# A macaron transformer block on eight cores: the entry in token halves with the power on GpSimd, and the router's exponentials moved ahead of every silu

### What is the reference?

```python
def ffn(x, w_router, w_gating, w_gate, w_up, w_down):     # 8 experts, all of them used, F = 512
    router_probs = softmax(x @ w_router)                   # [tokens, 8]
    gate_weights = softmax(x @ w_gating / 0.1)
    h = silu(x @ w_gate[e]) * (x @ w_up[e])                # per expert e
    cw = router_probs * gate_weights
    cw = cw / (sum(cw) + 1e-9)
    return sum over e of cw[:, e] * (h @ w_down[e])

x = x + 0.5 * ffn(layernorm(x))
x = x + attention(layernorm(x))    # 16 heads of 8, causal, with a bias from Pluecker lines
x = x + 0.5 * ffn(layernorm(x))    # same weights; layernorm is (x - mean) / sqrt(var + 1e-5)
```

### What was edited?

First layer: both halves of the tokens are loaded from SyncE's queue, and ScalarE's queue starts with the router's weights. The variance is taken by halves, the reciprocal square root is one GpSimd power for each half instead of eight small VectorE operations, and the four tiles are scaled after that. ScalarE splits the tokens before it rounds the first expert's weights. Both layers: the router's product waits for `xt_lo` only at its third matmul and writes bank 5; the first gate product waits for the weights' parts one at a time; the exponentials follow the logits directly, ahead of every silu, and the load of the silu table is placed right behind them. ScalarE's first table is that of the exponential; at the end of the attention no silu table is loaded. The numbers of `keep_clock` matmuls change at five places.

```diff
         def _(sp):
-            load_tokens(sp, 0)
+            for half in range(2):
+                load_tokens(sp, half)
...
+            def roots(half, var_done, done):
+                pair = slice(2 * half, 2 * half + 2)
+                pool.wait_ge(var_done, half + 1)
+                nc.gpsimd.tensor_tensor(norm.rstd[:, pair], norm.var[:, pair], root_power[:, pair], ALU.pow).then_inc(done, 1)
+            for half in range(2):
+                roots(half, first_var_in, first_rooted)
             pool.wait_ge(wr_ld, 32)
...
+            low_weights(1, 0)
             low_weights(0, 2)
-            for i in range(PARTS):
-                low_weights(1, i)
+            low_weights(1, 1)
+            low_weights(1, 2)
             experts(0)
...
         def _(act):
-            load_tokens(act, 1)
             act.wait_ge(wr_zero, 1)
             act.dma_start(wr_raw[:, 0:NE], w_router).then_inc(wr_ld, 16)
             act.dma_start(wr_raw[:, NE:NR], w_gating).then_inc(wr_ld, 16)
             act.wait_ge(tiny_set, 1)
-            nc.scalar.activation(tiny[:], tiny[:], ACT.Silu)
+            nc.scalar.activation(tiny[:], tiny[:], ACT.Exp)
...
             def experts(layer):
                 first = NE * layer
+                take_logits(layer)
+                if layer == 0:
+                    high_weights(1, 0)
+                exponentials(layer)
+                nc.scalar.activation(tiny[:], tiny[:], ACT.Silu)
                 for n in range(first, first + NE):
                     for f in range(FC):
-                        if third_chunk(n, f):
-                            high_part(n, 0)
-                            high_part(n, 1)
-                            exponentials(layer)
                         silu(n, f)
-                        if (n, f) > (first, 2):
+                        if (n, f) == (0, 1):
+                            high_weights(0, 2)
+                        if (n, f) > (first, 0):
                             high_part(*divmod(n * FC + f - 1, FC))
...
-            high_weights(0, 0)
             start_sum(0)
-            high_xt(0)
+            high_xt(0, 0)
+            high_xt(0, 1)
+            high_weights(0, 0)
             high_weights(0, 1)
-            high_weights(0, 2)
-            take_logits(0)
             experts(0)
...
                 exponential(p, g)
-            nc.scalar.activation(tiny[:], tiny[:], ACT.Silu)
             act.wait_ge(pv_done, NG + 1)
...
-            high_xt(2)
-            take_logits(1)
+            for half in range(2):
+                high_xt(2, half)
             start_sum(1)
             experts(1)
...
# VectorE
-            for t in range(NT):
-                if t % 2 == 0:
-                    dve.wait_ge(x_ld[t // 2], 16)
-                last = stats(t)
-            link(last)
-            normalise()
+            for half in range(2):
+                dve.wait_ge(x_ld[half], 16)
+                for t in (2 * half, 2 * half + 1):
+                    last = stats(t)
+                link(last)
+                variance(half, first_var_in)
+            for half in range(2):
+                dve.wait_ge(first_rooted, half + 1)
+                for t in (2 * half, 2 * half + 1):
+                    scale_tokens(t)
...
             def experts(layer):
                 first, final = NE * layer, NE * (layer + 1) - 1
+                shift_logits(layer)
+                softmaxes(layer)
+                expert_weights()
                 for n in range(first, final + 1):
                     for f in range(FC):
-                        if third_chunk(n, f):
-                            low_part(n, 1)
-                            softmaxes(layer)
-                            expert_weights()
...
# TensorE
             def router(layer):
+                pe.wait_ge(wr_done, 2)
+                pe.wait_ge(xt_hi_done, 2 * (2 * layer + 1))
+                nc.tensor.matmul(LT, wr_hi[:], xt_hi[:], start=True, stop=False)
+                nc.tensor.matmul(LT, wr_lo[:], xt_hi[:], start=False, stop=False)
                 pe.wait_ge(xt_lo_done, 2 * (2 * layer + 1))
-                pe.wait_ge(wr_done, 2)
-                product(LT, wr_hi[:], wr_lo[:], xt_hi[:], xt_lo[:], True, True).then_inc(logit_mm, 1)
+                nc.tensor.matmul(LT, wr_hi[:], xt_lo[:], start=False, stop=True).then_inc(logit_mm, 1)
...
+                    if q == 0:
+                        pe.wait_ge(w_part_hi, i + 1)
+                        nc.tensor.matmul(dst, w_hi[:, 0, w], xt_hi[:], start=True, stop=False)
+                        nc.tensor.matmul(dst, w_hi[:, 0, w], xt_lo[:], start=False, stop=False)
+                        pe.wait_ge(first_low, i + 1)
+                        last = nc.tensor.matmul(dst, w_lo[:, 0, w], xt_hi[:], start=False, stop=True)
...
             pe.wait_ge(idle_set, 1)
-            keep_clock(14)
+            keep_clock(5)
...
             turn_tokens(x_ld, (16, 16))
-            keep_clock(5)
+            keep_clock(2)
             turn(0)
-            keep_clock(5)
+            keep_clock(3)
             experts(0)
...
-            keep_clock(18, 6)
+            keep_clock(21, 6)
...
                     row_logits(s, i // 2, i % 2)
+                    if (s, i) == (0, 3):
+                        keep_clock(4, 7)
```

More of the change, by code:

```diff
@@ L23 @@
 EPS = 1e-5
-RSQRT_MAGIC = float(0x5F3759DF)
 CORES = 8
@@ L147, in macaron_block @@
         x_ld = [sem(f"x_ld{i}") for i in range(2)]
-        first_ld = [sem(f"first_ld{i}") for i in range(PARTS)]
+        first_ld = [sem(f"first_ld{i}") for i in range(2 * PARTS)]
         w_ld = [sem(f"w_ld{s}") for s in range(RAWS)]
@@ L199, in macaron_block @@
         qk_in = sem("qk_in")
+        first_var_in = sem("first_var_in")
+        first_rooted = sem("first_rooted")
         var_in = sem("var_in")
@@ L245, in macaron_block @@
         XC = [psum[:, b, 0:2 * P] for b in (2, 3)]
-        LT = psum[:, 7, :]
+        LT = psum[:, 5, :]
         LG = psum[:, 6, 0:NT * NR]
@@ L275, in split_after @@
                 return None
-            return {0: 0, 1: 1, 3: 2}.get(f)
+            return ({1: 1, 3: 2} if n == 0 else {0: 0, 1: 1, 3: 2}).get(f)
         def low_count(n, i):
-            return PARTS * (fresh(n) - 1) - 1 + i
+            return max(2, PARTS * (fresh(n) - 1) - 1 + i)
         def high_count(n, i):
-            return PARTS * (fresh(n) - 1) + i + 1
+            return {(0, 2): 4, (1, 0): 3}.get((n, i), PARTS * (fresh(n) - 1) + i + 1)
         def raw(n, cols):
@@ L365, in _ @@
         def _(sp):
-            load_tokens(sp, 0)
+            for half in range(2):
+                load_tokens(sp, half)
             def load_expert(n):
                 e, load = EXPERTS[n], fresh(n) - 1
-                done = [w_ld[load % RAWS]] * PARTS if n else first_ld
+                done = [w_ld[load % RAWS]] * PARTS if n > 1 else first_ld[PARTS * n:PARTS * (n + 1)]
                 sp.dma_start(raw(n, part(0)), w_gate[e]).then_inc(done[0], 16)
@@ L390, in load_later @@
                     sp.wait_ge(first_low, 2)
-                sp.wait_ge(w_low, low_count(n, PARTS - 1) - PARTS * RAWS)
+                sp.wait_ge(w_low, max(2, low_count(n, PARTS - 1) - PARTS * RAWS))
                 load_expert(n)
@@ L573, in _ @@
             for half in range(2):
-                pair = slice(2 * half, 2 * half + 2)
-                pool.wait_ge(var2_in, half + 1)
-                nc.gpsimd.tensor_tensor(norm.rstd[:, pair], norm.var[:, pair], root_power[:, pair], ALU.pow).then_inc(rooted2, 1)
+                roots(half, var2_in, rooted2)
             experts(1)
@@ L586, in _, with high_xt @@
             act.wait_ge(tiny_set, 1)
-            nc.scalar.activation(tiny[:], tiny[:], ACT.Silu)
[L589 to L592, removed]
+            nc.scalar.activation(tiny[:], tiny[:], ACT.Exp)
+            def high_xt(j, half):
+                act.wait_ge(xt_tr, 2 * j + half + 1)
+                nc.scalar.copy(xt_hi[:, HALVES[half]], (XC if j == 1 else XT)[half]).then_inc(xt_hi_done, 1)
             def take_logits(layer):
@@ L648, in high_weights @@
                 load = fresh(n) - 1
-                if load == 0:
-                    act.wait_ge(first_ld[i], 16)
+                if load < 2:
+                    act.wait_ge(first_ld[PARTS * load + i], 16)
                 else:
-                    act.wait_ge(w_ld[load % RAWS], 16 * PARTS * (load // RAWS + (load % RAWS > 0)))
+                    act.wait_ge(w_ld[load % RAWS], 16 * PARTS * (load // RAWS + (load % RAWS > 1)))
                 if i == PARTS - 1 and n >= 2:
@@ L659, in start_sum @@
                 nc.scalar.copy(f_acc, psum[:, 4, :]).then_inc(acc_set, 1)
+            start_sum(0)
+            high_xt(0, 0)
+            high_xt(0, 1)
             high_weights(0, 0)
-            start_sum(0)
-            high_xt(0)
             high_weights(0, 1)
-            high_weights(0, 2)
-            take_logits(0)
             experts(0)
```

(38 more changed lines are left out.)

### What did one profiled run look like?

How to read it: one execution, slowest core, us unless ns; L and a number is a source line. 1 busy time by engine, 2 the same in 40 slices (tenths; PEclk the granted TensorE clock), 3 DMA queues, 4 the chain that set the end, 5 groups by cost and what they waited for, 6 DMA issues and landing times.

```text
span 222.0 us, 3394 instructions; the slowest of 8 cores (217.5 to 222.0 us)
## 1 busy us (share of the span) xinstructions
PE 211.0 (95%) x1108; PEld 152.5 (69%) x1108; DVE 152.9 (69%) x417; ACT 145.9 (66%) x269; POOL 99.9 (45%) x127
## 2 busy tenths in 40 slices
PE   7898997999999999889999999999999999999994
PEld 2476785888888867457655445768687788888873
DVE  2937848577577888995899953635966767666681
ACT  2569875767767563785786788337966766866651
POOL 3151856976755826070043444100246765665420
PEclk9999999999999999996999999999999999999999
DMA  4992079847400000000000000540029720000001
GB/s 117 273 294 72 6 140 297 285 140 196 142 0 0 0 0 3 3 0 1 4 1 1 6 1 3 150 134 3 0 28 313 249 77 3 0 0 0 0 3 49
DMA packets 16354, 16.63 MB, mean 75 GB/s; under 512 B 1872, under 2 KB 10704, under 8 KB 16336
## 3 DMA queue, kind: packets, MB, share of 16 engines
q1 hardware_dynamic: 15776, 16.27, 25.0%
q10 hardware_dynamic: 560, 0.14, 0.3%
HBM read 16.07 MB, written 0.29 MB: 74 GB/s over the span
## 4 chain that ended last, share of the span: by engine, by line
PE 61%; DVE 16%; DMA 9%; ACT 8%; issue 3%; POOL 3%; DVEq 0%; ACTq 0%; POOLq 0%
PE psum L1144 13%; PE psum L1146 13%; PE psum L1145 13%; DMA shared<-cw_dram 6%; PE psum L1336 5%; PE psum L1306 4%; PE psum L1377 3%; PE psum L1359 3%; DVE psum L862 3%; ACT shared L615 2%; DVE qt L866 2%; DVE shared L898 2%; DMA x_sb<-in_L_attn_x 2%; PE psum L1259 1%; DMA cw_dram<-cw_rows 1%
## 5 line engine op out<-in xcount | busy, mean ns | idle before, releaser
L862 DVE TENSOR_TENSOR psum<-psum,shared 128x512 f32<-128x512 f32 x62 | 43.1, 698 | 31.8 <-ACT shared L615 31.5
L615 ACT ACTIVATE shared<-psum 128x512 f32<-128x512 f32 x62 | 37.0, 601 | 35.7 <-PE psum L1146 35.7
L1144 PE MATMUL psum<-xt_hi,w_hi 128*128 128x512 f32 x128 | 51.3, 401 | 1.8 <-ACT shared L615 1.2
L1146 PE MATMUL psum<-xt_hi,w_lo 128*128 128x512 f32 x128 | 50.7, 396 | 0.0
L1145 PE MATMUL psum<-xt_lo,w_hi 128*128 128x512 f32 x128 | 50.7, 396 | 0.0
L468 POOL TENSOR_TENSOR w_lo<-w_raw,w_hi 128x512 fp32r<-128x512 f32 x22 | 28.5, 1294 | 32.7 <-ACT w_hi L655 32.4
L866 DVE TENSOR_TENSOR qt<-psum,qt 128x512 fp32r<-128x512 f32 x62 | 42.2, 681 | 0.5 <-ACT qt L622 0.3
L622 ACT CAST qt<-psum 128x512 fp32r<-128x512 f32 x62 | 36.1, 585 | 2.7 <-DVE psum L862 2.6
L1144 PEld LDWEIGHTS psum<-xt_hi,w_hi 128*128 128x128 f32 x128 | 24.1, 188 | 9.4 <-ACT shared L615 2.0
L474 POOL TENSOR_TENSOR shared<-shared 128x512 f32<-128x512 f32 x14 | 18.1, 1293 | 26.0 <-DVE shared L898 25.9
L1146 PEld LDWEIGHTS psum<-xt_hi,w_lo 128*128 128x128 f32 x128 | 24.1, 188 | 5.7
(11 more groups left out here) (185 smaller groups left out, 288.6 us busy)
## 6 DMA issues: line engine op xcount, KB each, us to landing
shared<-cw_dram SPq DMA_DIRECT2D x16, 256.0 KB, 6.8
w_raw<-in_L_ffn_w_gate SPq DMA_DIRECT2D x8, 256.0 KB, 4.4
w_raw<-in_L_ffn_w_up SPq DMA_DIRECT2D x8, 256.0 KB, 5.3
w_raw<-in_L_ffn_w_down SPq DMA_DIRECT2D x8, 256.0 KB, 6.5
kcat<-in_L_ffn_w_gate SPq DMA_DIRECT2D x6, 256.0 KB, 5.7
kcat<-in_L_ffn_w_up SPq DMA_DIRECT2D x6, 256.0 KB, 6.5
kcat<-in_L_ffn_w_down SPq DMA_DIRECT2D x6, 256.0 KB, 7.8
qt<-mt SPq DMA_DIRECT2D x16, 2.0 KB
```

The source lines that it names most:

```text
L615: nc.scalar.activation(s_buf[:, f % 2, :], gate(n, f), ACT.Silu).then_inc(silu_done, 1)
L862: nc.vector.tensor_tensor(up(n, f), up(n, f), s_buf[:, f % 2, :], ALU.mult).then_inc(h_done, 1)
L1144: nc.tensor.matmul(o, a_hi, b_hi, start=start, stop=False)
L1146: return nc.tensor.matmul(o, a_lo, b_hi, start=False, stop=stop)
```

### What were the times without the change?

| | |
|---|---|
| median of three runs | 223.42 us |
| the profiled execution's own time | 223.8 us |
| its span on the slowest core (core 7) | 222.0 us |
| spans of cores 0 to 6 | 218.2, 221.0, 218.7, 218.4, 219.8, 218.8, 217.5 us |
| mean granted TensorE clock | 1.000 on cores 0, 3, 6; 0.992 on cores 1, 2, 4, 5, 7 |
| TensorE matmuls busy on core 7 | 211.0 us, 95% of the span |
| VectorE, ScalarE, GpSimd busy | 152.9, 145.9, 99.9 us |
| chain that ended last, by engine | PE 61%, DVE 16%, DMA 9%, ACT 8%, issue 3%, POOL 3% |

### What did the forecast say?

Where the change acts, the kernel was taken as bound first by latency up to the first expert products, then by TensorE. First layer 1.6, second layer 0.6 and attention 0.8 made 3.0 us, from 223.4 to 220.4, between 218.8 and 222.6.

### Did it help?

Run time went down by 1.5%.

The changed kernel takes 219.61 us (median of 4 runs, 218.99 to 219.90) beside 223.15 us of the kernel before (4 runs, 222.84 to 223.73): a ratio of 0.9848, 95% interval 0.9814 to 0.9883, or 3.5 us less. Seven experiments follow. The first four fell on a chip whose cores all showed a lower granted clock in the expert layers (the kernel before took 236.01 us there), so of them only stretches that this leaves alone are used, and three of them were run once more on another chip, where the kernel before took 222.62 us.

The account below looks back on a forecast made before the run.

Parts of the forecast that it names:

- The attention, 0.8 us forecast: Start of the attention: longer bridges of unused matmuls remove most of the clock dip, 0.8 us of near 1.1.
- The second layer, 0.6 us forecast: Second expert layer: TensorE's stop of 0.51 us goes; with the router's earlier start, 0.6 us.
- The entry: First layer's start: first scaling at about 6.0 us, last transposes 1.5 us earlier, 1.0 us left after losses.
- the low clock as a danger: First layer's entry: fewer unused matmuls may leave TensorE at its lower clock; in the slower case 224.3 us, slower at 0.07.
- The stop of 0.67 us: First layer, before 21.07 us: exponentials before all silus make two table loads one, hidden behind products; TensorE's stop goes.
- the table load before the first silu: First layer: silu table load now stands before the first silu; part of the slower case, 224.3 us, slower at 0.07.
- The wait for the spread expert weights: Third expert's wait for the spread weights: moves forward with the rest, neither gained nor lost.
- the first layer's gain of 1.6 us: First layer in all: 1.6 us from the earlier entry, 1.0 us left, and TensorE's stop of 0.67 us going.

Follow-up runs that it names:

- The first four: Changed kernel without the attention's new unused matmuls, 236.02 us; kernel before with only these, 234.71; changed kernel with second layer's exponentials put back; changed kernel with 14 starting matmuls.

### Why was the prediction right in its sum, and where it was wrong?

Forecast: 3.0 us less, 220.4 us; measured 3.5 us less, 219.6 us. The main cause of the outcome is the half clock at the start of the attention. Before the change TensorE stood still there for 0.7 us and, some 5 us later, for 1.0 us on every core, and on five of the eight the granted clock then fell to half, which made the stretch from the attention's first transpose to the output projection 48.6 us instead of 47.1. Seven more unused matmuls in those two stops keep the clock: with them taken out of the changed kernel the stretch was 48.6 us on all eight cores and the ratio to the kernel before went from 0.985 to 0.993, or 1.8 us.

- *The attention, 0.8 us forecast, of a cost near 1.1.* The mechanism was right, the term was mis-sized: it is 1.5 us on a core with the dip. The forecast went by the transposes, 0.66 us for four at the full clock against 1.06 at half; the slow stretch covers row logits as well. The whole cost could have been read from the cores of the trace before: 47.1 us on cores 0, 3 and 6, 48.6 on the five with a mean clock of 0.992.
- *The second layer, 0.6 us forecast.* Right in mechanism, and near in size at 0.7 to 0.8 us: 0.2 us ahead of the router (5.48 to 5.28 us from the output projection to it), whose first matmul now starts before the low part of the second half is done, and 0.5 to 0.6 us from the order. With only that layer's exponentials put back behind two silus, two table loads of 1.28 us stood between them again, TensorE stopped for 0.52 us, and from the router to the end it took 72.1 us instead of 71.5 on every core.
- *The entry, the last transposes 1.5 us earlier and 1.0 us left of it.* The router started 1.0 us earlier on the slowest core (10.45 to 9.43), and 0.7 by the median of the cores (9.9 to 9.2). Two things were not foreseen. The chain of eight VectorE operations was read on the slowest core, where it was the limit; on core 0 before the change the tokens were scaled from 6.55 us and turned at 8.60, behind 19 unused matmuls, so there it was fewer of these, not the power on GpSimd, that could bring the router forward. And it was the five behind the first transposes that had to go, not the 14: the changed kernel with 14 at the start and 2 behind the transposes had its router at 8.1 to 9.3 us, where it was 9.30 to 10.45 before. And the second half of the tokens now comes late: its statistics start at 5.1 to 6.1 us on five cores, where those of all four tiles were done by 5.3 us on every core before. Both halves are now on one queue; whether that is the reason was not tried. A second loss came behind the router: on six cores the first products ran at half clock, 0.43 us apart instead of 0.23, until 10.2 to 13.5 us. The forecast had the low clock as a danger and put it inside the 1.0 us.
- *The stop of 0.67 us between the second and the third silu of the first layer goes.* Right: it went on all eight cores. But it did not pay at once. On six cores the low clock took as much. The two with the full clock had a new stop of 0.54 to 0.55 us, 18 products earlier: ScalarE stood for 1.3 us before the exponentials, waiting for the second expert's gate weights, which the new order puts ahead of them, the silu table load came behind that, and TensorE waited for the second silu. The forecast had named the table load before the first silu only as a danger. So no core took less than 80.5 us from the router to the attention, which was the best core's time before. With 14 unused matmuls at the start instead of 5 the low clock was gone on all eight cores, and that stretch took 79.9 us on seven: 0.5 us that the shortened warm-up had hidden. The kernel took 218.1 us, a ratio of 0.979, whose interval still overlaps that of 0.985. The new stop was absent there too, but that is not the warm-up's doing alone: in an execution of this same kernel on another chip ScalarE of two cores waited 1.8 and 1.7 us for the gate weights, and TensorE stopped for 1.06 and 0.91.
- *The wait for the spread expert weights is neither gained nor lost.* Wrong for the first layer of the slowest core. In the trace before, VectorE waited 3.0 us for them there on core 7 and TensorE stopped for 0.75 and 0.45 us; cores 1 and 4 had a stop of 0.48, and these three were the three longest spans. After, no core had such a stop in that layer. In the second layer it holds: where VectorE waited longest for them, 1.8 us before and 2.4 us after, the layer took 72.4 and 71.8 us, 0.3 to 0.4 us more than on most cores. So the first layer's gain of 1.6 us on the slowest core, the very number forecast, is made up differently: 1.0 from the earlier router and 0.6 in the products, where 1.76 us of excess (82.23 against 80.47) gave way to 1.1 us of low clock. By the median of the cores the attention starts only 0.2 us earlier (90.7 to 90.5). The forecast missed that the rows of weights move further than the chunk that needs them: with the exponentials first, VectorE comes to the spread weights 6.4 us after their rows are written, in the old order 5.5 us after, where it doesn't wait. So the two DMAs have 0.9 us more. They can still be later than that: with 14 unused matmuls at the start, one core of eight took them up only 9.0 us after the rows, and it was the one with 80.5 us instead of 79.9 from router to attention.

The total was near in part by luck. On the slowest core the attention gave nearly twice its term, and the first layer gave its 1.6 us by another path: a wait went that the forecast had put at nothing, and the low clock or a new stop ate what the old stop should have given. Against the sum of 3.9 us between the two traced executions, the medians of four differ by 3.5.

The Trainium skill ("TensorE: Matmul & The Clock Gate", Part 1: The HAM clock gate) says of the clock that "the default state is throttled, and activity releases the throttle". The traces agree: TensorE began with 5 unused matmuls and then stood still, and the products were 0.43 us apart until about 13 us; it began with 14, and they were 0.23 us apart from the first.

### What carries over to other kernels?

When one program runs on eight cores, compare the same stretch across the cores of the trace before: a stretch that takes 47.1 us on three and 48.6 on five holds a cost that can be bridged, and its size is already there. Count unused matmuls at the start by the clock that the first real products run at, not by how soon the array is free: nine of them removed brought the router no earlier (8.1 to 9.3 us with them, 7.9 to 10.25 without) and cost up to 1.7 us from there to the attention (79.9 against 81.6 us). And when a table load or a small operation is moved ahead of the work, see what else now stands ahead of it: here a wait of 1.3 us for a DMA.

### What did the runs show of the hardware that was not expected?

- The clock that the profile prints can hide a slow start. In the kernel after it reads 1.00 on core 6 from 9 to 12 us, while the products are 0.43 us apart (first line, the number behind the busy times). The trace of that core holds no clock record before 13.45 us, where the products go over to 0.23 us, and a stretch without a record is printed as full clock. Core 2 has records from 4.4 us on: full clock, then 0.50 from 7.8 to 11.2 us (second line). So the start is read from the spacing of the products.

```profile
9.00:12.00 3.00, 3.00 (x9) 2.06 (x7) 1.72 (x3) 1.85 (x5) 0.00 (x0) 1.00 1.02 283
...
8.00:11.00 3.00, 2.44 (x8) 1.40 (x7) 2.09 (x5) 1.78 (x4) 0.62 (x2) 0.50 1.03 316
```

- In the kernel before, a stop of 1.0 us some 5 us after one of 0.7 us was followed by half the clock on five cores and not on three; with the changed kernel's bridges taken out, by half the clock on all eight. The same instructions at another moment come out differently, so one core's trace does not settle whether such a stop is harmless.
- A power of 128x2 elements on GpSimd took 0.73 us, and the eight dependent VectorE operations that it replaces, of 0.16 to 0.18 us, took 1.6 us, from 5.96 to 7.54. But those eight served all four tiles, 128x4 elements, and one power serves two: what is gained is that the first half's power runs while VectorE waits for the second half or works on it.
